# Four-layer graph network on one core: early table phases, packed slot records, and a reordered middle stage

### Which function is being tuned?

```python
x = _layernorm(x + _L0_gnn_ref(x, ..., edge_weight, src, dst), axis=-1)          # two graph convolutions
x = _layernorm(x + _L1_gnn_ref(x, edge_index, edge_attr_96, ...), axis=-1)       # attention over edges
x = _layernorm(x + _L2_gnn_ref(x, ..., src, dst), axis=-1)                       # neighbour sum and a two-layer MLP
x = _layernorm(x + _L3_gnn_ref(x, src, dst), axis=-1)                            # neighbour mean, applied twice
```

### What does the change do?

1. The end of a stage is split. `READY` is the value of `s_phase` for which the computing engines wait, `TABLES` the lower one for which GpSimd waits before its first gather. In B it is reached once the node table is complete, in C once B's rows are stored; in the other stages both are equal.
2. SyncE issues the first four index loads of B to G inside the stage before.
3. The node pass of A follows the gathers at LAG = 2 ticks, not 8.
4. Stage A, having loaded a group's slot records in 512 pieces, writes them back to a second table, `meta_p`, in tile order. B, C, F and G load from it, 128 pieces of 112 bytes a group.
5. In C, TensorE turns the weighted source rows after its convolution and edge products, not before; VectorE scans after mixing and normalising, not before.

```diff
-LAG = 8
+LAG = 2
+READY = dict(A=1, B=3, C=5, D=6, E=7, F=8, G=9)
+TABLES = dict(READY, B=2, C=4)
+            meta_pg = meta_p.rearrange("(g p t) f -> g p (t f)", p=P, t=T)
...
             def load_meta(st, sig, g):
-                sp.dma_start(meta[:, st.s, :, :], meta_g[g]).then_inc(sig.sems[st.s], 16)
+                sp.dma_start(meta[:, st.s].rearrange("p t f -> p (t f)"), meta_pg[g]).then_inc(sig.sems[st.s], 16)
...
+            def first_sources(phase, group):
+
+                settle(sp)
+                for g in range(DEPTH):
+                    load_source(Step(g, g, 0, NG), signals(phase)["source_in"], group(g))
...
             def phase_a(at):
                 if st := at(0):
-                    free((sg["src_in"], st.back(DEPTH)))
-                    load_meta(st, sg["meta_in"], st.g)
+                    free((sg["src_in"], st.back(DEPTH)), (sg["ids_stored"], st.back(DEPTH)))
+                    sp.dma_start(meta[:, st.s, :, :], meta_g[st.g]).then_inc(sg["meta_in"].sems[st.s], 16)
...
+                if st := at(2):
+                    sp.wait_ge(*sg["meta_in"].of(st))
+                    settle(sp)
+                    sp.dma_start(meta_pg[st.g], meta[:, st.s].rearrange("p t f -> p (t f)"))\
+                        .then_inc(sg["ids_stored"].sems[st.s], 16)
                 if st := at(3):
                     save(st, sg["own_out"], sg["src_in"], flat(own[:, st.s]), x_own)
+                    if is_last(st):
+                        landed(sg, "ids_stored")
+                        for g in range(DEPTH):
+                            load_meta(Step(g, g, 0, NG), signals("B")["meta_in"], g)
+                        sp.wait_ge(s_places_out, 16)
+                        landed(sg, "copied")
+                        sp.sem_inc(s_phase, 1)
...
                 if st := at(4):
                     save(st, sb_["h_stored"], sb_["conv_out"], flat(h[:, st.s2]), h_t)
+                    if is_last(st):
+                        landed(sb_, "ids_stored")
+                        first_sources("C", lambda g: g)
+                        landed(sb_, "h_stored")
+                        sp.sem_inc(s_phase, 1)
...
             def phase_d(at):
-                if st := at(0):
+                if (st := at(0)) and not is_first(st):
...
             ticks(sp, NG, 2, phase_d)
+            landed(sd, "src_in")
+            first_sources("E", lambda g: NG - 1 - g)
             finish(sd, "x2_stored")
...
             def phase_c(at):
-                if st := at(1):
-                    pe.wait_ge(*sc["weighted"].of(st))
-                    if old := st.back(2):
-                        pe.wait_ge(*sc["scanned"].of(old))
-                    turn(pe, 2 + st.s2, xw[:, st.s2]).then_inc(sc["src_turned"].sem, 1)
                 if st := at(2):
...
                     times_cols(pe, 4 + st.s2, ea_c[:, st.s2], w["L1_gnn_We"][:, :]).then_inc(sc["e_done"].sem, 1)
+                    pe.wait_ge(*sc["weighted"].of(st))
+                    if old := st.back(2):
+                        pe.wait_ge(*sc["scanned"].of(old))
+                    turn(pe, 2 + st.s2, xw[:, st.s2]).then_inc(sc["src_turned"].sem, 1)
...
             def phase_c(at):
-                if st := at(1):
-                    dve.wait_ge(*sc["src_turned"].of(st))
-                    dve.wait_ge(*sc["flags_in"].of(st))
-                    old = st.back(2)
-                    scan(sc, st, "scanned", seg, s2, psum[2 + st.s2][0:D, :], False, old and sc["conv_done"].of(old))
                 if st := at(3):
                     dve.wait_ge(*sc["x_in"].of(st))
                     mix(sc, st, x[:, st.s], half, y1, "ln1_act")
...
                 if st := at(3):
                     ln_aggr(dve, sc, 1, st)
+                if st := at(1):
+                    dve.wait_ge(*sc["src_turned"].of(st))
+                    dve.wait_ge(*sc["flags_in"].of(st))
+                    old = st.back(2)
+                    scan(sc, st, "scanned", seg, s2, psum[2 + st.s2][0:D, :], False, old and sc["conv_done"].of(old))
```

More of the change, by code:

```diff
@@ L56 @@
 DMA_SIGNALS = {
-    "A": dict(meta_in=1, x_in=1, src_in=4, own_out=1, copied=1, h_stored=1, x1_stored=1),
+    "A": dict(meta_in=1, ids_stored=1, x_in=1, src_in=4, own_out=1, copied=1, h_stored=1, x1_stored=1),
     "B": dict(meta_in=1, flags_in=1, x_in=1, own_in=1, src_in=4, h_stored=1, x2_stored=1, x3_stored=1,
@@ L181, in gnn_kernel @@
     meta_t = dram("meta_t", (EP, NF), I32)
+    meta_p = dram("meta_p", (EP, NF), I32)
     flags_f = dram("flags_f", (EP,), BF16)
@@ L539, in load_source, with landed @@
                 sp.dma_start(srcs[:, st.s, :, :], source_g[g]).then_inc(sig.sems[st.s], 16)
-            def finish(sg, *names):
+            def landed(sg, *names):
                 for n in names:
@@ L545, in finish, with is_last, is_first @@
                         sp.wait_ge(sg[n].sems[s], sg[n].bases[s] + 16 * sg[n].per * in_slot[s])
+            def finish(sg, *names):
+                landed(sg, *names)
                 sp.sem_inc(s_phase, 1)
+            def is_last(st):
+                return isinstance(st.g, int) and st.g == NG - 1
+            def is_first(st):
+                return isinstance(st.g, int) and st.g < DEPTH
+            def first_sources(phase, group):
+                settle(sp)
+                for g in range(DEPTH):
+                    load_source(Step(g, g, 0, NG), signals(phase)["source_in"], group(g))
             sg = signals("A")
@@ L580, in _ @@
             ticks(sp, NG, LAG + 6, phase_a)
-            sp.wait_ge(s_places_out, 16)
-            finish(sg, "own_out", "copied", "h_stored", "x1_stored")
+            finish(sg, "own_out", "h_stored", "x1_stored")
             sb_ = signals("B")
@@ L611, in _ @@
             ticks(sp, NG, 7, phase_b)
-            finish(sb_, "h_stored", "x2_stored", "x3_stored", "ids_stored")
+            finish(sb_, "x2_stored", "x3_stored")
             sc = signals("C")
@@ L646, in phase_c @@
                         sp.dma_start(e_t[st.g], e_c[0:D, st.s2, :]).then_inc(sc["e_stored"].sems[st.s], 16)
+                        if is_last(st):
+                            landed(sc, "src_in")
+                            first_sources("D", lambda g: NG - 1 - g)
                     if st := at(7):
@@ L697, in _ @@
             ticks(sp, NG, 2, phase_e)
+            landed(se, "src_in")
+            first_sources("F", lambda g: NG - 1 - g)
             finish(se, "x3_stored")
@@ L716, in phase_f @@
                 if st := at(4):
+                    if is_last(st):
+                        landed(sf, "src_in")
+                        first_sources("G", lambda g: NG - 1 - g)
                     sp.wait_ge(*sf["ln1_act"].of(st))
@@ L830, in _ @@
             own = deep_rows[0]
-            pool.wait_ge(s_phase, 1)
+            pool.wait_ge(s_phase, TABLES["A"])
             def phase_a(at):
@@ L845, in _ @@
             sb_ = signals("B")
-            pool.wait_ge(s_phase, 2)
+            pool.wait_ge(s_phase, TABLES["B"])
             def phase_b(at):
@@ L863, in sources @@
                 xs = deep_rows[0]
-                pool.wait_ge(s_phase, PHASES.index(phase) + 1)
+                pool.wait_ge(s_phase, TABLES[phase])
                 def body(at):
@@ L916, in _ @@
             pe.wait_ge(s_numbers, 3)
-            pe.wait_ge(s_phase, 1)
+            pe.wait_ge(s_phase, READY["A"])
             def count(st):
@@ L970, in _ @@
             seg, x2_c, g_c, xo_c = col_tiles[:4]
-            pe.wait_ge(s_phase, 2)
+            pe.wait_ge(s_phase, READY["B"])
             def phase_b(at):
@@ L1013, in _ @@
             seg, ea_c, e_c, h_c = col_tiles[:4]
-            pe.wait_ge(s_phase, 3)
+            pe.wait_ge(s_phase, READY["C"])
             def phase_c(at):
-                if st := at(1):
-                    pe.wait_ge(*sc["weighted"].of(st))
-                    if old := st.back(2):
-                        pe.wait_ge(*sc["scanned"].of(old))
-                    turn(pe, 2 + st.s2, xw[:, st.s2]).then_inc(sc["src_turned"].sem, 1)
                 if st := at(2):
@@ L1051, in _ @@
             sc_c, ex_c, wv_c = head_tiles
-            pe.wait_ge(s_phase, 4)
+            pe.wait_ge(s_phase, READY["D"])
             def phase_d(at):
@@ L1096, in _ @@
             seg, rst, g_c = col_tiles[:3]
-            pe.wait_ge(s_phase, 5)
+            pe.wait_ge(s_phase, READY["E"])
             def phase_e(at):
@@ L1123, in _ @@
                 xs, seg = deep_rows[0], col_tiles[0]
-                pe.wait_ge(s_phase, PHASES.index(phase) + 1)
+                pe.wait_ge(s_phase, READY[phase])
                 def phase_fg(at):
@@ L1153, in _ @@
             x_c, h_c = col_tiles[:2]
-            act.wait_ge(s_phase, 1)
+            act.wait_ge(s_phase, READY["A"])
             act.wait_ge(s_pool_const, 8)
@@ L1199, in _ @@
             seg, x2_c, g_c, xo_c = col_tiles[:4]
-            act.wait_ge(s_phase, 2)
+            act.wait_ge(s_phase, READY["B"])
```

(29 more changed lines are left out.)

### What did one profiled run look like?

One profiled execution on the slowest core, in us unless ns is written; L12 is line 12 of the kernel. 1 busy time (PEld: TensorE's weight loads), 2 busy tenths in 40 slices (PEclk: granted clock), 3 DMA queues, 4 the chain that ended last, 5 costly groups with the idle time before them and its releaser, 6 DMA issues.

```text
span 4695.1 us, 95102 instructions
## 1 busy us (share of the span) xinstructions
PE 2724.9 (58%) x15494; PEld 2037.4 (43%) x15494; DVE 3000.3 (64%) x12233; ACT 2262.3 (48%) x6177; POOL 3215.7 (68%) x3161
## 2 busy tenths in 40 slices
PE   0887576999967877788888677753333111111111
PEld 0777575777756666444444455532222111111111
DVE  2888345777756666699999577755555444444444
ACT  0665464767656666466666345445555211211112
POOL 3776554777757666576664677767777677777777
PEclk9998567999988898899999677765555555555555
DMA  3777985888868788555554455546666433333332
GB/s 78 205 206 184 149 192 154 239 237 235 236 173 218 206 219 212 144 143 141 140 142 121 111 133 136 132 117 175 175 174 176 94 84 81 80 80 79 79 73 53
DMA packets 947731, 704.65 MB, mean 150 GB/s; under 512 B 544486, under 2 KB 882348, under 8 KB 947520
## 3 DMA queue, kind: packets, MB, share of 16 engines
q1 hardware_dynamic: 754770, 499.37, 38.4%
q0 software_dynamic: 100352, 146.21, 17.0%
q10 hardware_dynamic: 92526, 58.22, 4.7%
HBM read 457.84 MB, written 273.29 MB: 156 GB/s over the span
## 4 chain that ended last, share of the span: by engine, by line
issue 31%; PE 20%; POOL 18%; DVE 15%; DMA 8%; ACT 4%; DVEq 1%; POOLq 1%; SPq 1%; ACTq 0%
POOL deep_rows L753 11%; PE bank L377 9%; PE bank L365 6%; POOL out_dram L759 6%; PE bank L383 4%; DMA deep_rows<-x_t,srcs 3%; ACT rows L449 2%; DMA deep_rows<-in_x_dram 2%; DVE ln_st L391 2%; POOL src_rows L753 1%; DMA srcs<-source 1%; DVE deep_cols L1530 1%; DVE ln_mv L403 1%; DVE rows L1541 1%; DVE hot_hi L1557 1%
## 5 line engine op out<-in xcount | busy, mean ns | idle before, releaser
L365 PE MATMUL bank<-ident,deep_rows 128*96 128x128 f32 x4312 | 769.5, 326 | 1453.6 <-DMA deep_rows<-mean_t,srcs 853.9
L753 POOL DMA_INDIRECT deep_rows<-x_t,srcs x1176 | 1215.9, 1034 | 526.2 <-issue 344.2
L449 ACT ACTIVATE rows<-rows,ln_s 128x96 f32<-128x96 f32 x2352 | 905.5, 457 | 1132.4 <-DVE ln_s L434 1109.5
L365 PEld LDWEIGHTS bank<-ident,deep_rows 128*96 128x96 f32 x4312 | 577.0, 151 | 1675.0 <-DMA deep_rows<-mean_t,srcs 665.4
L1530 DVE TENSOR_TENSOR_SCAN cols<-flag,cols,bank 96x512 f32<-96x512 bf16 x485 | 618.1, 1275 | 841.5 <-PE bank L365 788.8
L377 PE MATMUL bank<-L_gnn_W,cols 96*128 96x96 f32 (+1 forms) x3136 | 574.7, 300 | 214.7 <-ACT cols L1332 70.5
L377 PEld LDWEIGHTS bank<-L_gnn_W,cols 96*128 96x128 f32 (+1 forms) x3136 | 470.6, 209 | 374.1 <-issue 183.4
L377 PE MATMUL bank<-L_gnn_W_loop,cols 97*128 97x96 f32 x3136 | 573.3, 302 | 58.8 <-ACT cols L1186 57.6
L753 POOL DMA_INDIRECT deep_rows<-in_x_dram,meta x392 | 399.1, 1018 | 236.5 <-issue 148.8
L753 POOL DMA_INDIRECT deep_rows<-h_t,srcs x392 | 402.7, 1027 | 212.6 <-issue 110.3
L753 POOL DMA_INDIRECT src_rows<-node_t,meta x392 | 397.3, 1013 | 207.9 <-issue 140.5
(11 more groups left out here) (176 smaller groups left out, 4654.8 us busy)
## 6 DMA issues: line engine op xcount, KB each, us to landing
deep_rows<-x_t SPq DMA_DIRECT2D x490, 192.0 KB
x_t<-rows SPq DMA_DIRECT2D x294, 192.0 KB
h_t<-rows SPq DMA_DIRECT2D x196, 192.0 KB
deep_rows<-x_own SPq DMA_DIRECT2D x196, 192.0 KB
x_t<-rows ACTq DMA_DIRECT2D x196, 192.0 KB
flag<-flags_b SPq DMA_DIRECT2D x294, 96.0 KB
x_own<-deep_rows SPq DMA_DIRECT2D x98, 192.0 KB
flag<-flags_f SPq DMA_DIRECT2D x196, 96.0 KB
```

The source lines that it names most:

```text
L365: last = pe.transpose(order(psum[bank][0:D, :])[:, :, t], rows[:, t, :], ident[:, :])
L449: last = act.activation(result[:, t, :], y[:, t, :], ACT.Identity, bias=sc[:, st.s2, 6, t:t + 1], scale=sc[:, st.s2, 5, t:t + 1])
L753: pool.indirect_dma_start(out=tile, out_offset=None, in_=table, in_offset=bass.IndirectOffsetOnAxis(ap=index, axis=0), bounds_check=table. ...
```

### How fast was the old version?

| what | value |
|---|---|
| median of 3 runs | 4693.46 us (4691.67 to 4700.43) |
| profiled execution, its own time | 4696.7 us |
| span in the profile | 4695.1 us |
| busy PE, DVE, ACT, POOL | 2724.9, 3000.3, 2262.3, 3215.7 us |
| DMA packets | 947,731, of which 544,486 under 512 bytes |
| loads of `meta` in all | 490 of 14 KB |
| chain that ended last | issue 31%, PE 20%, POOL 18%, DVE 15%, DMA 8% |

### What did the forecast say?

The prediction saw stages with different limits: nearly full transfers in A, VectorE in D, mostly GpSimd in E and F, GpSimd in the last. Gains of 12 + 12 + 35 + 60 = 119 us gave 4575 us, range 4505 to 4640 us.

### Did it help?

The kernel now needs 2.3% less time.

The changed kernel took 4584.15 us (median of 4, 4581.16 to 4587.98) against 4693.35 us for the kernel before (median of 4). The ratio is 0.9765, with a 95% interval of 0.9748 to 0.9782: 109 us or 2.3% faster.

What follows compares the result with a forecast made beforehand.

Steps and rivals of the forecast that it cites:

- The sum: Whole kernel: gains of 12 + 12 + 35 + 60 = 119 us, so 4575 us.
- The order in C: Stage C: with the turn moved, a tick takes about 7.7 us at half clock, 5.2 at full; 45 us gained.
- The path: Stage C: a tick runs scan, products, edge product, twelve transposes, scan; near 5.3 us at full clock, about 9 at half.
- With the turn moved, eight transposes run beside the scan: Stage C: moving the turn makes a tick about 7.7 us at half clock, 5.2 us at full; 45 us gained.
- The forecast floor of C: Stage C after the change: a tick at full clock takes 5.2 us, GpSimd's pace.
- 12 us for 29.3: Stage A: six ticks off the end, about 33 us, less shared transfer engines and added record writes; 12 us expected.
- 35 us for 18.1: Stage B: about 20 us of start overlapping A's tail, perhaps 15 us from smaller record loads; 35 us gained.
- The 20 us taken for its start: Start of B: record load (4.47 us), gathers (6.15 us) and issue between, about 20 us, now overlap A's tail.
- The smaller loads: Stage B's pace: smaller record loads remove some stalls, perhaps 15 us more.
- The start of C: Stage C: the early gathers give 15 us more, beside 45 us from the order.
- the four later starts: Stages D to G: index loads issued earlier save about 3 us at each of four starts, 12 us in all.
- The way to end slower: Stage C: turn waits behind products, half clock throughout, 7.7 us a tick, 755 us; kernel about 4770 us; slower: 0.04.

### Why was the prediction right, and where it was not?

The main cause of the 109 us is stage C, 620.3 us before and 566.0 after, and in it the order of the work. With both engines' old order put back into the changed kernel, C took 617.1 us and the kernel 4616.64 us, ratio 0.987 instead of 0.9765. The next part is A's shorter lag (29.3 us in A; with LAG 8 again the ratio was 0.984), then the start and the pace of B (18.1 us).

**The sum was right, 4575 us against 4584.15 us; two of its terms were off in opposite directions.** A brought 17 us more than forecast and B 17 us less. That they cancel is luck, though either alone would have stayed in the range.

**The order in C was sized right, 45 us, but the loop behind it was another.** The prediction took a tick of C as about 5.3 us at the full clock (its parts add up to 5.47) and 9 us at the half, and expected 5.2 and 7.7 after the change. The traces bear this out. From scan to scan, without the first six, C has 91 ticks: 554.2 us before and 509.5 after, so the pace brought 44.7 us. Before, 65 ticks with a mean clock above 0.95 took 5.42 us on average, and the nine with a mean clock below 0.75 took 8.6 to 9.0 us. After, 65 above 0.95 took 5.27, no tick had a mean clock below 0.75, and the longest took 6.99.

The path was read wrong. The prediction has scan, products, edge product, twelve transposes, scan, one after the other (the products are the sixteen convolution instructions, the turn is the last four of the transposes), and leaves ScalarE out. The old kernel's timeline shows what the products wait for (start us, us, engine, line, operation):

```profile
1556.33 1.27 DVE L1530 TENSOR_TENSOR_SCAN cols<-flag,cols,bank 96x512 f32<-96x512 bf16 x1 [0.61 <-PE bank L365]
...
1557.62 0.71 PE L377 MATMUL bank<-L_gnn_W,cols 96*128 96x96 f32 x2 [1.52 <-DVE cols L1530]
...
1562.83 1.73 PE L365 MATMUL bank<-ident,deep_rows 128*96 128x128 f32 x8
...
1564.39 0.60 PE L365 MATMUL bank<-ident,rows 128*96 128x128 f32 x4
...
1565.30 1.28 DVE L1530 TENSOR_TENSOR_SCAN cols<-flag,cols,bank 96x512 f32<-96x512 bf16 x1 [4.66 <-PE bank L365]
...
1565.42 0.46 PE L377 MATMUL bank<-L_gnn_W,cols 96*128 96x96 f32 x2 [0.43 <-ACT cols L1270]
...
1567.93 1.54 ACT L449 ACTIVATE rows<-rows,ln_s 128x96 f32<-128x96 f32 x4 [2.74 <-DVE ln_s L434]
...
1571.20 0.58 ACT L1270 ACTIVATE cols<-bank 96x512 f32<-96x512 f32 x1
...
1571.88 0.43 PE L377 MATMUL bank<-L_gnn_W,cols 96*128 96x96 f32 x2 [1.52 <-DVE cols L1530]
```

The last row names the scan as what released the products, because it ended at about the same time. But the products of a tick need the scan of the tick before. What they really waited for is the copy at L1270, which ended at 1571.78, 0.10 us before them; the row at 1565.42 names it outright. In every steady tick of C, before and after the change, the products start 0.10 us (in a quarter of the ticks 0.23 or 0.24) after the end of that copy. Elsewhere the scan cannot be what they wait for: the products at 1577.13 began while a scan that started at 1576.09 and takes 1.27 us was still running.

So the loop runs from the products through the edge product, the transposes, the turn, VectorE's scan and layer-norm steps, ScalarE's layer-norm result and the copies behind it, to products again. In the old order it spans two ticks: products at 1557.62 to products at 1571.88 are 14.26 us, the first tick at the half clock. VectorE's new order puts the layer-norm steps ahead of the scan, which adds one tick to what the loop may span. TensorE's new order puts the turn behind the products, which takes one tick away, and leaves eight transposes out of the loop (1.92 us at the half clock in the slowest order, 1.04 at the full). With both, the loop again spans two ticks, but shorter: at the full clock 10.70 us, from products at 1469.12 to products at 1479.82 in the changed kernel. The tick behind it, part of it at the half clock, was closed by a shorter path inside one tick, past VectorE: ScalarE waited for the edge product and the transposes before its copies.

```profile
1469.12 0.46 PE L381 MATMUL bank<-L_gnn_W,cols 96*128 96x96 f32 x2 [0.92 <-ACT cols L1318]
...
1479.82 0.43 PE L381 MATMUL bank<-L_gnn_W,cols 96*128 96x96 f32 x2 [1.32 <-DVE cols L1578]
...
1484.00 0.59 ACT L1304 ACTIVATE cols<-bank 96x512 f32<-96x512 f32 x1 [1.07 <-PE bank L387]
...
1485.26 0.59 ACT L1312 ACTIVATE cols<-bank 96x512 f32<-96x512 f32 x1 [0.24 <-PE bank L369]
1485.75 0.58 ACT L1318 ACTIVATE cols<-bank 96x512 f32<-96x512 f32 x1
...
1486.44 0.43 PE L381 MATMUL bank<-L_gnn_W,cols 96*128 96x96 f32 x2 [0.78 <-DVE cols L1578]
```

The runs agree with the count in every case:

| order in C | ticks the loop spans | C, us | ratio of the kernel |
|---|---|---|---|
| both old | 2 | 617.1 | 0.987 |
| both new | 2, eight transposes fewer | 566.0 | 0.977 |
| VectorE's new alone | 3 | 537.5 | 0.971 |
| TensorE's new alone | 1 | 1281.4 | 1.129 |
| both old, ScalarE's copies first | cut | 536.3 | 0.972 |
| TensorE's new alone, copies first | cut | 572.8 | 0.978 |

The last two rows show that the path goes through ScalarE: moving its two copies ahead of the layer-norm result, with nothing else touched, took 713 us off the slowest order (5286.81 to 4573.67) and 73 us off the old one (4616.64 to 4543.54). The ticks are read from the program and the timelines. The Trainium skill, Trainium Architecture — The Big Picture, Inside one NeuronCore, says that each engine has its own instruction stream and that they meet only at semaphores; the traces agree: in the slowest order ScalarE's copy for the products (L1318) had its input from the transposes that ended about 1513.5, and ran only at 1517.89, behind the layer-norm result (L453) in its own stream.

**"With the turn moved, eight transposes run beside the scan" is the step that was half right.** They do leave the loop, but the turn's move on TensorE is a loss beside VectorE's reorder alone: putting TensorE's order back made the kernel faster, 4545.5 us at 0.971 against 0.977. The gain that the prediction gave to the turn's move comes from VectorE's.

**The forecast floor of C, 5.2 us a tick by GpSimd's pace, holds for the better order, not for the change.** 566.0 us over 98 groups are 5.8 us; with VectorE's order alone 537.5 us are 5.5, and there the chain of waits between 1500 and 1530 is mostly GpSimd's gathers and their issue, and the loads that they wait for:

```profile
by line: issue 50.4%; POOL deep_rows L802 33.2%; DMA deep_rows<-h_t,srcs 10.7%; DMA srcs<-source 9.7%; DVE rows L1567 1.9%; POOLq L802 1.4%; POOLq L136 0.3%; POOLq L327 0.2%; DVEq L1565 0.1%; POOLq L919 0.1%
```

**A was mis-sized, 12 us for 29.3.** The prediction took six ticks as 33 us and gave most of it back to fuller transfer engines and to the record write-back. The 33 us were right: with LAG 8 A took 722.6 us, with LAG 2 687.5 on the same chip, 35 us less. The transfer engines did get fuller, 0.97 of the time for 0.89, but took next to nothing back. The write-back cost 1 us of A (687.5 with it, 686.5 without), which one trace of each can't tell from nothing.

**B was mis-sized the other way, 35 us for 18.1.** On another chip, with A and B as in the kernel before, B took 571.6 us, and with A and B as changed 559.9, so it gained 11.7 there. The 20 us taken for its start was nearly the whole gap, 18.9 us from A's end to B's first products. Half of it stays, 9.7 us: A's last store is waited for until 707.5, ScalarE and VectorE then work out a table of inverse square roots (`spread_r`) until 710.6, and the first group still has to be weighed, turned and scanned. The prediction counted none of this. The smaller loads were to save 15 us of its pace; with 512 pieces again B took 564.6 us, and in the kernels with 128 pieces 558.9 to 562.7, so they save 2 to 6 us. The Trainium skill, DMA: Bandwidth & Descriptors, Why small descriptors are slow (HBM only), names a fixed overhead for each packet. Removing 136,417 packets made no measurable difference to the whole kernel, 0.9767 for 0.9765, so no run here shows that overhead at the end of the time.

**The start of C and the four later starts came out near their forecast.** With the new order alone in the kernel before C took 577.0 us; with the early start and the smaller loads too it took 564.0 in the run with LAG 8, 13 us for 15 forecast (the smaller loads by themselves made 0.7 us there). D to G gained 12.6 us for 12, in part by luck: from the last layer-norm result of one stage to the first of the next, the four starts lost 1.7, 1.4, 2.0 and 2.6 us, 7.7 in all, and the rest, mostly in E, is not explained.

**The way to end slower was the right suspect.** The prediction priced "the turn now waits behind the products" at 4770 us. It happens when VectorE's order is not changed with it, and then costs far more: 5286.81 us, with the clock at 0.60 and 13.0 us a tick for the 7.7 forecast, because the loop then also holds VectorE's layer-norm steps and ScalarE's part.

### What carries over to other kernels?

When a pipeline's engines run their parts of a tick in fixed order, write down each loop through all engines and count the ticks that it spans; its length divided by that count is the least that the pace can be, and the largest of these decides, unless an engine's own work takes longer. Moving one part on one engine changes the count, so two moves that look like one idea can have opposite signs: try each alone. A small copy that the next engine needs should not stand behind a result that waits for a third engine.

### What did the runs show of the hardware?

The named releaser of a wait can be the wrong one where two events end within 0.1 us of each other: the profile has the products at 1571.88 released by the scan, though the program waits for that of the tick before.

In these orders of C, where TensorE waited longer its clock was lower, and its work slower. In the loop of one tick, with a wait of about 5 us in each 13.0 us, the mean clock in C was 0.60 and the sixteen product instructions took 3.70 us; with the loop cut at ScalarE it was 0.98 and they took 2.02 us. Of the 13.0 us tick, about 3 us are the half clock alone (3.70 for 2.00 us of products, 1.71 for 0.86 of the edge product, 0.87 for 0.45 of the turn).
